# Attention as one list of batches of four groups, and a front with zeros multiplied first, norms and correlation rows by tile and another order of splits

## The chip, the cores and the metric

The kernel runs on one core of a Trainium2 chip. The metric is the time of one execution on the device in microseconds (us). Three executions of the kernel before were timed, and one was profiled. All operands are float32; products that need the precision are made of three matmuls of a high and a low part.

## The reference, cut to what matters

x is 3072x128, adj 3072x3072. What the change touches:

```python
corr = hidden @ hidden.T
corr = corr / jnp.linalg.norm(corr, axis=1, keepdims=True)
f = (A_Global + corr) @ h0 @ w_hf.T
f0, f1 = jnp.split(f, 2, axis=-1)
x = h2 + jax.nn.relu(f0 + h1) * f1
for b in range(2):                       # two blocks, two heads of 64
    q, k, v = (split_heads(x @ w[b].T) for w in (wq, wk, wv))
    score = jnp.tanh(jnp.einsum('hnd,hmd->hnm', q, k))
    att = jnp.einsum('hnm,hmd->hnd', score, v)
    x = x + jax.nn.relu(merge(att) @ ffn_w[b].T + ffn_b[b])
```

Behind that come cosine similarities of all rows with a top 3 and a mix of neighbours, a layer norm, two Chebyshev graph layers with adj, and a last layer norm. The change does not touch these.

## The kernel before

Nodes are handled in 6 tiles of 512 (TILES, TW), or 24 blocks of 128 (BLOCKS). One program per engine is written out by hand in its order; semaphores tie them together. TensorE is PE, VectorE DVE, ScalarE ACT, GpSimd POOL, SyncE SP.

**Preparation.** The correlation product is never formed: corr @ h0 is x times (the Gram matrix of x times w_h), in rows divided by the norm. PE makes the Gram matrix from the rows of x (L734), then for each tile h0 (`h0_of`, L743) and a product with 256 columns (`uc_of`, L752), of which half gives the squared norm with x (DVE, `norm_of`: product L1086, sum L1089) and half the rows of the correlation term (ACT, `corr_of`). POOL takes the inverse root for three tiles at once (L333) and scales their rows (L348). SP loads the rows of x, w_h and the columns of x in 256 KB pieces, then chunks of adj.

**Front pass.** A @ h0 goes over 6 tiles of 12 chunks of 128x1024 (512 KB). ACT rounds a chunk to a high part (`high_part`, L431), DVE subtracts it for the low part (`low_part`, L1069), and PE does six matmuls (`adj_chunk`, L709 to L711). There are six raw buffers (SP reloads one once the low part is made) and four of each part. In tile 0 PE turns the scaled correlation rows of all six tiles into columns, four transposes ahead of each of chunks 5 to 10 (L799), into banks 2 to 7, and ACT copies them to plane_y; tile 1 waits for all. In tiles 1 to 5 the gates, h2, keys and values of the tile before are done ahead of chunks 3, 6 and 9.

**Attention.** For each of 2 blocks and 6 tiles of queries there are 24 groups of 128 keys. `score` is six matmuls into two of six PSUM banks (three slots, SLOTS), ACT takes tanh of both heads at once (L532, 128x1024), and `weigh` multiplies it with the values into bank 6 (L829). PE takes 3 groups at a time, 8 batches a tile, the scores one batch ahead inside the tile; six buffers (PROBS) hold tanh. Bank 7 serves the side matmuls of the tile before: `feed`, `keys`, `values`, `y_to_rows`, `unit_to_columns` and the `queries` of the next, each before a given batch; ACT evacuates them behind given groups (`first`, `later`). DVE copies bank 6 to sum_stage (`att_of`) and makes low parts.

Of the kernel before, what the change touches and what calls it, by code (L numbers as in the profile page):

```python
# [23 lines left out]
P = 128  # L24
# [22 lines left out]
PROBS = 2 * SLOTS  # L47
BATCHES = BLOCKS // SLOTS
# [5 lines left out]
CREDIT = 1  # L54
KB = 1024
# [10 lines left out]
def gnn_kernel(nc, x_rows_d, x_cols_d, adj_t, w_h, w_hf, wq, wk, wv, ffn_w, ffn_b, cheb_w, cheb_b, out):  # L66
    with ExitStack() as ctx:
# [54 lines left out]
        def at(name, kb, width, dt=F32):  # L122
# [44 lines left out]
        gram_ready, gram_kept = sem("gram_ready"), sem("gram_kept")  # L167
# [36 lines left out]
            tanh_done: SLOTS, probs_used: PROBS, cos_kept: BANKS, index_done: 2, exp_done: 2,  # L204
# [118 lines left out]
        def _(pool):  # L323
# [14 lines left out]
            for half in range(2):  # L338
                pool.wait_ge(uc_summed, TILES // 2 * (half + 1))
                some = slice(BLOCKS // 2 * half, BLOCKS // 2 * (half + 1))  # L340
                inv_root(inv_norm[:, some], squares[:, some], BLOCKS // 2).then_inc(norm_kept, 1)

                pool.wait_ge(norm_kept, half + 1)
                pool.wait_ge(uc_kept, TILES // 2 * (half + 1))
                for t in range(TILES // 2 * half, TILES // 2 * (half + 1)):
                    part = cols(corr[:, t * TW:(t + 1) * TW])
                    scale = inv_norm[:, BPT * t:BPT * (t + 1)].unsqueeze(2).to_broadcast([P, BPT, P])
                    pool.tensor_tensor(out=part, in0=part, in1=scale, op=ALU.mult).then_inc(corr_scaled, 1)  # L348
# [80 lines left out]
        def _(act):  # L429
# [52 lines left out]

            weights = ((whf_s, w_hf), (wq_s, wq), (wk_s, wk), (wv_s, wv), (ffn_s, ffn_w), (ffnb_s, ffn_b),
                       (cheb_s, cheb_w), (chebb_s, cheb_b))
            for c in range(CHUNKS):
# [4 lines left out]
                for i in range(TILES):  # L490
                    if c == min(9 + i, CHUNKS - 1):
                        act.wait_ge(corr_turned, i + 1)
                        copy(plane_y[:, i * TW:(i + 1) * TW], bank(2 + i)).then_inc(corr_kept, 1)
            with act.Fori(1, TILES) as t:
                for c in range(CHUNKS):
# [5 lines left out]
                    if c == 11:  # L501
                        kv0_of(t - 1)

# [32 lines left out]
            for b in range(LAYERS):  # L536
# [3 lines left out]
                def first(g):  # L540
                    f = last_tile[b]
                    if b == 0 and g == 5:
                        last_gate_of(f)
                    if b == 0 and g == 14:
                        k_hi_of(0, TILES - 1, f + 3)
                    if b == 1 and g == 5:
                        relu_of(0, TILES - 1, f)
                    if b == 1 and g == 11:
                        k_hi_of(1, TILES - 1, f + 1)
                    if g == 20:  # L550
# [4 lines left out]
                def tile_t(t):  # L555
                    f = job_f(b, t - 1)

                    def later(g):
                        if g == 5:
                            relu_of(b, t - 1, f)  # L560
                        if b == 0 and g == 11:
                            k_hi_of(1, t - 1, f + 1)
                        if b == 1 and g == 17:
                            unit_hi_of(t - 1, f + 2)
                        if g == 20 and not isinstance(t, int):
                            q_hi_of(t + 1, f + 3)
                        if g == 20 and isinstance(t, int) and b == 0:
# [131 lines left out]
        def _(pe):  # L699
# [29 lines left out]

            for j in range(BLOCKS):  # L730
# [57 lines left out]

            front = (h0_hi, h0_lo, hi_front, lo_front)
            pe.wait_ge(h0_kept, TILES)  # L790
            pe.wait_ge(ident_set, 2)
            for c in range(CHUNKS):
                i = c - 5
                if 0 <= i < TILES:

                    pe.wait_ge(uc_kept, TILES)
                    pe.wait_ge(corr_scaled, i + 1)
                    for q in range(BPT):
                        mm = pe.transpose(bank(2 + i)[:, q * P:(q + 1) * P], corr[:, (BPT * i + q) * P:(BPT * i + q + 1) * P], ident[:, :])  # L799
# [695 lines left out]
```

## Time and profile before

| | us |
|---|---|
| median of 3 runs | 1345.80 |
| lowest, highest | 1343.89, 1346.44 |
| the profiled execution | 1345.22 |
| its span, first to last instruction | 1343.5 |
| PE busy in the span | 1254.0 (93%) |
| ACT, DVE, POOL busy | 859.0, 745.3, 192.5 |

Busy time counts the instructions that an engine works on, and matmuls of one engine overlap at their ends; so the time from one start to the next is the better price of a matmul. Idle time of an engine counts only where a later instruction of the chain that ends last had to wait for it. The chain is 79% PE. The program has three parts: preparation and front pass to 161 us, attention to about 694 us, and the rest.

### The profile page before, as it was taken

Reading aid. Unit: us, or ns where it says so; the run is one execution under the profiler, and the core shown is the slowest. Engines: PE = TensorE matmul, PEld = TensorE weight load, DVE = VectorE, ACT = ScalarE, POOL = GpSimd, SP = SyncE. Lnnn points to the kernel's source line nnn. Section 1 sums busy time; section 2 is a strip of 40 time slices with the busy share of each in tenths; the row PEclk is TensorE's granted clock in tenths of the full one; section 3 lists DMA queues with packets and bytes.
Section 4 is the critical chain, followed back from the end, with each engine's and each line's share of the span. In section 5 each row is a group of like instructions: output and inputs, shape, how many; then the busy total and the mean of one; then the engine's idle time right before and its main releaser. Section 6 shows DMA issues by size and latency. Waiting matters only on the chain.

```text
span 1343.5 us, 18642 instructions
## 1 busy us (share of the span) xinstructions
PE 1254.0 (93%) x6098; PEld 809.2 (60%) x6098; DVE 745.3 (55%) x823; ACT 859.0 (64%) x1027; POOL 192.5 (14%) x249
## 2 busy tenths in 40 slices
PE   8999999999999999999988776569999999999996
PEld 7777644444444444444446554427887778888774
DVE  4887501000100010111119999988888898888996
ACT  3776555546555555555559887716777777777673
POOL 2200000000000000000003588860000000000332
PEclk9999999999999999999999888879999999999998
DMA  6988300000001000000005000049998889999883
GB/s 212 329 290 297 128 0 1 0 1 0 1 0 48 1 9 0 9 8 9 9 1 217 28 25 26 23 129 321 333 325 301 310 304 327 340 335 323 308 318 120
DMA packets 58481, 193.84 MB, mean 144 GB/s; under 512 B 7424, under 2 KB 11264, under 8 KB 58304
## 3 DMA queue, kind: packets, MB, share of 16 engines
q1 hardware_dynamic: 54432, 184.51, 39.0%
q0 software_dynamic: 2704, 6.03, 1.5%
q10 hardware_dynamic: 1296, 2.62, 0.6%
q8 instruction: 33, 0.54, 0.2%
q14 instruction: 16, 0.13, 0.0%
HBM read 189.99 MB, written 3.15 MB: 144 GB/s over the span
## 4 chain that ended last, share of the span: by engine, by line
PE 79%; DVE 9%; POOL 7%; issue 3%; DMA 2%; ACT 1%; POOLq 0%; DVEq 0%; SPq 0%; ACTq 0%
PE ps L829 19%; PE ps L822 17%; PE ps L709 11%; PE ps L711 11%; PE ps L710 11%; DVE top_i L1318 3%; DVE top_v L1316 3%; POOL gather L381 3%; POOL plane_x L401 1%; POOL exp_stage L396 1%; PE ps L726 1%; PE ps L870 1%; PE ps L838 1%; DMA raw_cheb<-in_adj_t 1%; PE ps L1004 1%
## 5 line engine op out<-in xcount | busy, mean ns | idle before, releaser
L532 ACT ACTIVATE probs<-ps 128x1024 f32<-128x1024 f32 x288 | 272.9, 1029 | 208.6 <-PE ps L822 208.6
L431 ACT ACTIVATE hi_cheb<-raw_cheb 128x1024 fp32r<-128x1024 f32 x253 | 266.3, 1059 | 99.8 <-PE ps L711 67.9
L1069 DVE TENSOR_TENSOR lo_cheb<-raw_cheb,hi_cheb 128x1024 fp32r<-128x1024 f32 x253 | 308.1, 1243 | 38.7 <-ACT hi_cheb L431 32.8
L829 PE MATMUL ps<-probs,v_rows 128*64 128x512 f32 x1152 | 265.7, 600 | 0.0
L829 PEld LDWEIGHTS ps<-probs,v_rows 128*64 128x64 f32 x1152 | 75.2, 136 | 150.9 <-issue 118.6
L822 PE MATMUL ps<-q_hi,k_hi 64*128 64x512 f32 x576 | 125.2, 431 | 1.5 <-DVE q_lo L1069 1.5
L709 PE MATMUL ps<-hi_cheb,a_hi 128*128 128x512 f32 x288 | 118.4, 411 | 0.1
L822 PE MATMUL ps<-q_lo,k_hi 64*128 64x512 f32 x576 | 113.6, 390 | 0.0
L822 PE MATMUL ps<-q_hi,k_lo 64*128 64x512 f32 x576 | 113.5, 390 | 0.0
L711 PE MATMUL ps<-hi_cheb,a_lo 128*128 128x512 f32 x288 | 112.7, 391 | 0.0
L710 PE MATMUL ps<-lo_cheb,a_hi 128*128 128x512 f32 x288 | 112.5, 391 | 0.0
L971 PE MATMUL ps<-unit_hi,block_split 128*128 128x512 f32 x144 | 66.2, 460 | 45.9 <-ACT cos_rows L431 43.1
L333 POOL TENSOR_TENSOR inv_norm<-squares,half_power 128x4 f32 (+1 forms) x8 | 11.5, 1439 | 677.7 <-DVE squares L1182 654.3
L822 PEld LDWEIGHTS ps<-q_hi,k_hi 64*128 64x128 f32 x576 | 54.1, 184 | 86.7 <-issue 65.8
L709 PE MATMUL ps<-hi_cheb,z_hi 128*128 128x512 f32 x264 | 104.9, 397 | 0.2 <-DVE lo_cheb L1069 0.2
L711 PE MATMUL ps<-hi_cheb,z_lo 128*128 128x512 f32 x264 | 103.1, 390 | 0.0
L710 PE MATMUL ps<-lo_cheb,z_hi 128*128 128x512 f32 x264 | 103.0, 390 | 0.0
L1069 DVE TENSOR_TENSOR lo_front<-raw_front,hi_front 128x1024 fp32r<-128x1024 f32 x72 | 89.2, 1266 | 21.5 <-ACT hi_front L431 20.7
L431 ACT ACTIVATE hi_front<-raw_front 128x1024 fp32r<-128x1024 f32 x72 | 75.5, 1058 | 26.3 <-PE ps L711 23.8
L431 ACT ACTIVATE cos_rows<-ps 128x512 f32<-128x512 f32 x144 | 74.0, 633 | 20.2 <-DVE top_i L1318 9.7
L1316 DVE MAX8 top_v<-cos_rows 128x8 f32<-128x3072 f32 x24 | 80.4, 3350 | 1.5 <-ACT cos_rows L431 1.4
L1318 DVE FIND_INDEX8 top_i<-top_v,cos_rows 128x8 uint32<-128x3072 f32 x24 | 80.4, 3352 | 0.0
(161 smaller groups left out, 1779.0 us busy)
## 6 DMA issues: line engine op xcount, KB each, us to landing
raw_cheb<-in_adj_t SPq DMA_DIRECT2D x264, 512.0 KB, 5.2
raw_front<-in_adj_t SPq DMA_DIRECT2D x72, 512.0 KB, 4.9
adj_kept<-in_adj_t SPq DMA_DIRECT2D x6, 512.0 KB, 10.1
x_rows_s<-in_x_rows SPq DMA_DIRECT2D x6, 256.0 KB, 4.7
plane_x<-in_x_cols SPq DMA_DIRECT2D x6, 256.0 KB, 5.7
plane_x<-in_x_rows ACTq DMA_DIRECT2D x1, 1536.0 KB, 6.4
y_scratch<-y_rows SPq DMA_DIRECT2D x6, 256.0 KB, 2.6
out_rows<-out_stage POOLq DMA_DIRECT2D x5, 256.0 KB, 4.6
```

The lines of the kernel that those rows point to most:

```text
L381: pool.indirect_dma_start(gather[:, (j % GATHERS) * TOP + k, :], None, y_dram[:, :], bass.IndirectOffsetOnAxis(ap=top_i[:, j * 8 + k:j * 8 ...
L431: return act.activation(dst, src, ACT.Copy)
L532: act.activation(probs[g % PROBS], ps[:, HEADS * s * TW:HEADS * (s + 1) * TW], ACT.Tanh).then_inc(tanh_done, 1)
L709: pe.matmul(dst, zh[:, zj], hi[:, part], start=(j == 0), stop=False)
L710: pe.matmul(dst, zh[:, zj], lo[:, part], start=False, stop=False)
L711: mm = pe.matmul(dst, zl[:, zj], hi[:, part], start=False, stop=(j == BLOCKS - 1))
L822: mm = pe.matmul(bank(HEADS * (g % SLOTS) + h), k[half, g * P:(g + 1) * P], q[half, t * TW:(t + 1) * TW], start=(i == 0), stop=(i == len(t ...
L829: mm = pe.matmul(bank(6)[h * DH:(h + 1) * DH, :], v_rows[b][:, g * P + h * DH:g * P + (h + 1) * DH], probs[g % PROBS][:, h * TW:(h + 1) * TW],
L971: pe.matmul(dst, hi, unit_hi[:, nodes], start=True, stop=False)
L1069: return dve.tensor_tensor(out=dst, in0=a, in1=b.bitcast(F32), op=ALU.subtract)
L1316: dve.max(top, cos_rows[j % 2][:, :]).then_inc(top_done, 1)
L1318: dve.max_index(top_i[:, j * 8:(j + 1) * 8], top, cos_rows[j % 2][:, :]).then_inc(index_done, 1)
```

## The change

- PE multiplies a cleared 128x512 buffer twice (WARM) before the rows of x have landed; DVE clears it.
- The product for the norms is written over the rows of x; their sum (`norm_sum_of`) moves from the preparation to chunk 4 of each tile. POOL takes root and scaling tile by tile in a loop, into turn_stage. PE turns one tile (`corr_to_columns`) ahead of chunk 8 of each tile, always into bank 6, and ACT copies it behind chunk 11. `agg_of` waits for its own tile's copy.
- h0's high and low parts are made three tiles ahead instead of two, and behind the step of the tile in hand.
- Chunk 0 of tile 0 waits for all copies of the correlation rows; before, that was ahead of chunk 5.
- Attention: batches of 4 groups, 6 a tile, 8 tanh buffers. All 72 batches of both blocks stand in one list, and scores run one batch ahead across tiles and blocks. Side jobs stand at new places: ACT's behind groups 7, 15 and 19.

```diff
-PROBS = 2 * SLOTS
-BATCHES = BLOCKS // SLOTS
+BATCH = 4
+PROBS = 2 * BATCH
+BATCHES = BLOCKS // BATCH
+WARM = 2
...
POOL
-            for half in range(2):
-                pool.wait_ge(uc_summed, TILES // 2 * (half + 1))
-                some = slice(BLOCKS // 2 * half, BLOCKS // 2 * (half + 1))
-                inv_root(inv_norm[:, some], squares[:, some], BLOCKS // 2).then_inc(norm_kept, 1)
...
+            with pool.Fori(0, TILES) as t:
+                pool.wait_ge(uc_summed, t + 1)
+                rows = bass.ds(t * BPT, BPT)
+                inv_root(inv_norm[:, rows], squares[:, rows], BPT).then_inc(norm_kept, 1)
+
+                pool.wait_ge(norm_kept, t + 1)
+                pool.wait_ge(uc_kept, TILES)
+                pool.wait_ge(corr_turned, CREDIT + t)
+                scale = inv_norm[:, rows].unsqueeze(2).to_broadcast([P, BPT, P])
+                pool.tensor_tensor(out=cols(turn_stage[:, :]), in0=cols(corr[:, tile(t)]), in1=scale,
+                                   op=ALU.mult).then_inc(corr_scaled, 1)
...
ACT
+            h0_hi_of(2)
             for g in range(TILES):
-                if g + 2 < TILES:
-                    h0_hi_of(g + 2)
                 corr_of(g)
+                if g + 3 < TILES:
+                    h0_hi_of(g + 3)
                 if g >= 2:
                     high_part(0, 0, g - 2, hi_front)
...
+            def corr_cols_of(tau):
+                act.wait_ge(corr_turned, CREDIT + tau + 1)
+                copy(plane_y[:, tile(tau)], bank(6)).then_inc(corr_kept, 1)
...
-                for i in range(TILES):
-                    if c == min(9 + i, CHUNKS - 1):
-                        act.wait_ge(corr_turned, i + 1)
-                        copy(plane_y[:, i * TW:(i + 1) * TW], bank(2 + i)).then_inc(corr_kept, 1)
+                if c == CHUNKS - 1:
+                    corr_cols_of(0)
...
                     if c == 11:
                         kv0_of(t - 1)
+                        corr_cols_of(t)
...
PE
+            pe.wait_ge(warm_set, 1)
+            for i in range(WARM):
+                pe.matmul(bank(7), turn_stage[:, 0:P], turn_stage[:, :], start=True, stop=True)
...
+            def corr_to_columns(tau):
+                pe.wait_ge(corr_scaled, tau + 1)
+                pe.wait_ge(corr_kept, tau + CREDIT)
+                turn(bank(6), turn_stage).then_inc(corr_turned, 1)
...
             pe.wait_ge(h0_kept, TILES)
+            pe.wait_ge(uc_kept, TILES)
...
             for c in range(CHUNKS):
-                i = c - 5
-                if 0 <= i < TILES:
...
+                if c == 8:
+                    corr_to_columns(0)
                 adj_chunk(0, 0, c, *front)
-            pe.wait_ge(corr_kept, TILES)
...
+                    if c == 8:
+                        corr_to_columns(t)
...
+            batches = [(b, t, k) for b in range(LAYERS) for t in range(TILES) for k in range(BATCHES)]
+            queries(0, 0, 0)
+            pe.wait_ge(side_done, first_q[0] + 1)
+            score_batch(0, 0, 0)
+            for i, (b, t, k) in enumerate(batches):
+                jobs_before_scores(b, t, k)
+                if i + 1 < len(batches):
+                    b1, t1, k1 = batches[i + 1]
+                    if k1 == 0:
+                        pe.wait_ge(side_done, job_f(b1, t1 - 1) if t1 else first_q[b1] + 1)
+                    score_batch(b1, t1, k1)
+                if k == 0:
+                    pe.wait_ge(att_kept, CREDIT + TILES * b + t)
+                jobs_before_weighing(b, t, k)
+                weigh_batch(b, t, k)
...
DVE
+            dve.memset(turn_stage[:, :], 0.0).then_inc(warm_set, 1)
             h0_lo_of(0)
             h0_lo_of(1)
+            h0_lo_of(2)
             for g in range(TILES):
-                if g + 2 < TILES:
-                    h0_lo_of(g + 2)
                 norm_of(g)
+                if g + 3 < TILES:
+                    h0_lo_of(g + 3)
...
+            def norm_sum_of(tau):
+                dve.tensor_reduce(squares[:, bass.ds(BPT * tau, BPT)], cols(x_rows_s[:, tile(tau)]), AX_X,
+                                  ALU.add).then_inc(uc_summed, 1)
```

In the list, `jobs_before_scores` holds the feed (k = 1) and the queries (k = 4) of every tile, `jobs_before_weighing` the keys or y_to_rows (k = 2) and the values or unit_to_columns (k = 3); tile 0 of block 0 has its last gate, f1 and h2 at k = 1 and 2.

## Rows read from the trace of the kernel before

**Rows 1.** Stretches: length, busy PE, PEld, DVE, ACT, POOL, granted clock, DMA share, GB/s

```profile
12.00:29.10 17.10, 16.26 (x100) 14.55 (x99) 11.16 (x16) 7.98 (x14) 4.74 (x3) 1.00 0.45 178
29.10:56.80 27.70, 24.35 (x116) 19.21 (x115) 24.13 (x21) 20.63 (x24) 10.82 (x6) 1.00 0.91 315
56.80:160.90 104.10, 104.05 (x433) 77.98 (x432) 78.31 (x75) 67.48 (x74) 0.00 (x0) 1.00 0.75 259
164.30:700.00 535.70, 533.67 (x3058) 252.28 (x3059) 57.10 (x89) 294.96 (x330) 5.03 (x5) 1.00 0.02 6
```

**Rows 2.** Timeline of PE in attention: start, us, engine, line, shapes, records, idle before

```profile
237.39 0.50 PE L822 MATMUL ps<-q_hi,k_hi 64*128 64x512 f32 x2
...
239.66 2.80 PE L829 MATMUL ps<-probs,v_rows 128*64 128x512 f32 x12
242.39 0.51 PE L822 MATMUL ps<-q_hi,k_hi 64*128 64x512 f32 x2
...
250.73 5.37 PE L829 MATMUL ps<-probs,v_rows 128*64 128x512 f32 x24
256.03 0.51 PE L822 MATMUL ps<-q_hi,k_hi 64*128 64x512 f32 x2
...
258.23 0.40 PE L822 MATMUL ps<-q_hi,k_hi 64*128 64x512 f32 x2
...
260.85 1.51 PE L829 MATMUL ps<-probs,v_rows 128*64 128x512 f32 x6
```

**Rows 3.** Timeline of ACT at the same start of a tile

```profile
257.05 5.61 ACT L532 ACTIVATE probs<-ps 128x1024 f32<-128x1024 f32 x6 [4.72 <-PE ps L822]
```

**Rows 4.** Timeline of the weight loads there, the fourth group's

```profile
258.12 0.19 PEld L822 LDWEIGHTS ps<-q_hi,k_hi 64*128 64x128 f32 x2 [0.16 <-ACT probs L532]
```

**Rows 5.** Timeline of SP and PE at the program's start

```profile
0.87 2.77 SPq L291 DMA_DIRECT2D x_rows_s<-in_x_rows  x6
3.63 8.55 PE L734 MATMUL ps<-x_rows_s 128*128 128x128 f32 x48 [3.63 <-DMA x_rows_s<-in_x_rows]
```

**Rows 6.** Stretches of the Gram matmuls, columns as in rows 1

```profile
3.60:9.20 5.60, 5.57 (x26) 5.57 (x27) 0.00 (x0) 0.00 (x0) 0.00 (x0) 1.00 0.99 331
9.50:12.00 2.50, 2.50 (x23) 2.50 (x22) 0.00 (x0) 0.00 (x0) 0.00 (x0) 1.00 1.06 404
```

**Rows 7.** Timeline of PE and ACT in tiles 0 and 1 of the front pass

```profile
34.26 0.50 PE L709 MATMUL ps<-hi_front,h_hi 128*128 128x512 f32 x1 [0.79 <-DVE lo_front L1069]
...
52.61 0.49 PE L709 MATMUL ps<-hi_front,h_hi 128*128 128x512 f32 x1 [1.61 <-DVE lo_front L1069]
...
56.84 1.02 PE L770 MATMUL ps<-plane_x,wh_s 128*128 x2
...
48.28 0.60 ACT L431 ACTIVATE plane_y<-ps 128x512 f32<-128x512 f32 x1 [1.24 <-PE ps L799]
```

**Rows 8.** Timeline of PE in tile 0: transposes of two successive tiles

```profile
38.49 0.60 PE L799 MATMUL ps<-ident,corr 128*128 128x128 f32 x4
...
40.32 0.60 PE L799 MATMUL ps<-ident,corr 128*128 128x128 f32 x4
```

**Rows 9.** Timeline of POOL and DVE in the front pass

```profile
36.41 6.07 POOL L348 TENSOR_TENSOR corr<-corr,inv_norm 128x512 f32<-128x512 f32 x3
...
37.54 2.06 DVE L1069 TENSOR_TENSOR lo_front<-raw_front,hi_front 128x1024 fp32r<-128x1024 f32 x1
...
62.10 1.23 DVE L1069 TENSOR_TENSOR lo_front<-raw_front,hi_front 128x1024 fp32r<-128x1024 f32 x1 [1.79 <-ACT hi_front L431]
```

**Rows 10.** Stretch with columns as in rows 1, and timeline of ACT in it

```profile
34.00:54.00 20.00, 18.14 (x90) 14.73 (x91) 16.55 (x13) 15.32 (x18) 8.40 (x4) 1.00 0.98 353
...
51.69 1.06 ACT L431 ACTIVATE hi_front<-raw_front 128x1024 fp32r<-128x1024 f32 x1 [0.92 <-DMA raw_front<-in_adj_t]
```

**Rows 11.** Timeline of PE and DVE in block 1, tile 1 of attention

```profile
493.91 0.66 PE L726 MATMUL ps<-ident,y_stage 128*128 128x128 f32 x4
...
498.47 0.69 DVE L1188 TENSOR_TENSOR turn_stage<-y_rows,inv_norm 128x512 f32 x1 [1.34 <-POOL inv_norm L333]
```

More of the change, by code:

```diff
@@ L541, in first @@
                     f = last_tile[b]
[L542 removed]
+                    if b == 0 and g == 7:
                         last_gate_of(f)
[L544 removed]
+                    if b == 0 and g == 15:
                         k_hi_of(0, TILES - 1, f + 3)
[L546 removed]
+                    if b == 1 and g == 7:
                         relu_of(0, TILES - 1, f)
[L548 removed]
+                    if b == 1 and g == 15:
                         k_hi_of(1, TILES - 1, f + 1)
[L550 removed]
+                    if g == 19:
                         q_hi_of(1, second_q[b])
@@ new lines, in score_batch, with weigh_batch, jobs_before_scores @@
+            def score_batch(b, t, k):
+                for g in range(k * BATCH, (k + 1) * BATCH):
+                    score(b, t, g)
+            def weigh_batch(b, t, k):
+                for g in range(k * BATCH, (k + 1) * BATCH):
+                    weigh(b, t, g)
+            def jobs_before_scores(b, t, k):
+                if t == 0:
+                    f = last_tile[b]
+                    if b == 0 and k == 1:
+                        last_gate(f)
+                    if b == 0 and k == 2:
+                        last_h2(f + 2)
+                    if b == 1 and k == 1:
+                        feed(0, TILES - 1, f)
+                    if k == 4:
+                        pe.wait_ge(side_done, second_q[b])
+                        queries(b, 1, second_q[b])
+                else:
+                    f = job_f(b, t - 1)
+                    if k == 1:
+                        feed(b, t - 1, f)
+                    if k == 4 and t < TILES - 1:
+                        queries(b, t + 1, f + 3)
+                    if k == 4 and t == TILES - 1 and b == 0:
+                        queries(1, 0, first_q[1])
@@ new lines, in jobs_before_weighing @@
+            def jobs_before_weighing(b, t, k):
+                if t == 0:
+                    f = last_tile[b]
+                    if b == 0 and k == 1:
+                        last_f1(f + 1)
+                    if k == 2:
+                        keys(b, f + (3 if b == 0 else 1))
+                    if k == 3:
+                        values(b, f + (4 if b == 0 else 2))
+                else:
+                    f = job_f(b, t - 1)
+                    if b == 0 and k == 2:
+                        keys(1, f + 1)
+                    if b == 1 and k == 2:
+                        y_to_rows(f + 1)
+                    if b == 0 and k == 3:
+                        values(1, f + 2)
+                    if b == 1 and k == 3:
+                        unit_to_columns(t - 1, f + 2)
```

107 lines of the change are left out of this document (15 added, 92 removed).

## The prediction

> **What bounds the kernel now.** I read the view of stretches first, because the change touches only the first 700 of 1343.5 us [rows 1]. The reader is to see two stretches there in which TensorE (PE) is as good as never idle: the front pass after its start (104.05 of 104.10 us) and the attention (533.67 of 535.70 us). In such a stretch only PE's own instruction time, and what lies between its runs of like matmuls, is worth anything; ACT is busy 294.96 of 535.70 us and DVE 57.10. The first two stretches, the preparation (12 to 29.1 us) and tile 0 of the front pass (29.1 to 56.8 us), have 0.84 and 3.35 us of idle PE. I then read PE's instructions in order of time, in the attention first [rows 2], since what repeats there repeats 72 or 96 times, and ACT's and the weight loads' beside them [rows 3, 4]. After that came the start [rows 5, 6], the front [rows 7 to 10] and the side work [rows 11].
>
> **Attention, what is removed.** Before, a tile of 24 groups goes in 8 batches of 3. Scores run one batch ahead of the weighing, but only within a tile: its first two score batches stand together, and so do its last two weighing batches. So a tile has 7 runs of scores (six of 3 groups, one of 6) and 7 of weighing (likewise). [rows 2] prices them by start times. A score run of 3 takes 239.66 - 237.39 = 2.27 us, a weighing run of 3 242.39 - 239.66 = 2.73 us, a weighing run of 6 256.03 - 250.73 = 5.30 us. Hence a weighing group costs (5.30 - 2.73) / 3 = 0.857 us and each weighing run 0.16 us extra. Scores of one group: the three groups from 256.03 to 258.23 take 2.20 us, of which 0.11 is the start after a change of kind (the fourth group, at 258.23, has no such start); so 0.69 us for a group, and 2.27 - 3 x 0.69 = 0.20 us extra for a run. A pair of runs thus costs 0.36 us over its groups. The six groups of scores at a tile's start take 260.85 - 256.03 = 4.82 us where 6 x 0.69 + 0.20 = 4.34 would do: 0.48 us lost, since the scores have three PSUM slots, and from the fifth group on they come at ACT's pace, (5.61 - 1.03) / 5 = 0.92 us a tanh [rows 3].
>
> A tile before: 6 x 2.27 + 4.82 + 6 x 2.73 + 5.30 = 40.12 us without its side matmuls; 12 tiles are 481.4 us. After, there are 72 batches of 4 in one list: one score run of 8 groups at the very start, 70 pairs of runs of 4, one weighing run of 8 at the very end. A score run of 4 is 2.27 + 0.69 = 2.96, a weighing run of 4 is 2.73 + 0.857 = 3.59, a pair 6.55 us. The first run of 8 is 4.82 + 2 x 0.92 = 6.66 us (still at ACT's pace), the last 5.30 + 2 x 0.857 = 7.01. Sum 6.66 + 70 x 6.55 + 7.01 = 472.2 us. **Attention: -9.2 us.** The side matmuls (feed, keys, values, queries and so on) are the same ones; they only stand at other boundaries between runs, each of them in place of a change of kind as before, so I take them at no change.
>
> **What could take it back there.** The new thing is a fourth score group in each run: it needs the slot of the first, so it waits for a tanh of its own run (before, that happened 12 times, now 71). The rows show this very case at the start of a tile. The run starts at 256.03 [rows 2], its first tanh at 257.05 [rows 3], and the weight load of the fourth group is released at 258.12, after 0.16 us of idle [rows 4]. Its matmul starts at 258.23, as if there had been no wait. So the price is 0.0 us, with a margin of about 0.1 us that is already used up. Bounds: nothing below, as the group can't start before the one ahead of it; above, the 0.23 us by which the fifth group is late at ACT's pace (0.92 - 0.69). I take 0, because the row is exactly this situation. Other waits have cover. The row sum copy att_kept has a score run of 2.96 us before the weighing that needs the bank. ACT has 4 x 0.92 us plus one side job in a pair of 6.55 us. The longest side chain is the one from rows of y (493.91) to the scaled unit rows (498.47 + 0.69), 5.25 us [rows 11]; its next matmul is now 0.6 + 3.59 + 2.96 = 7.15 us behind, so 1.9 us of cover are left.
>
> **Start.** Records of the Gram matmuls come every 5.60 / 26 = 215 ns until 9.2 us and every 2.50 / 23 = 109 ns from 9.5 us [rows 6]: with 2 x 128 columns a record, that is the 1.2 and the 2.4 GHz level (the granted clock's column reads 1.00 in both, so it is read from the spacing). PE had worked since 3.63 us [rows 5], 5.6 us, when it rose, and the 24 matmuls end at about 12.0. Now DVE clears a 128x512 buffer, at about 0.7 us for an operation of that size [rows 11], from about 0.9 us, when the first DMA is issued [rows 5], and PE multiplies it twice. A 128x512 f32 matmul is 2048 columns, 1.7 us at the low level, so the zeros last from about 1.6 to 5.0 us and hold the Gram matmuls back by 1.4 us. If the clock rises as long after the first work as before, at 7.2 us, the 24 matmuls take 5.2 x 0.43 + 18.8 x 0.22 = 6.4 us and end at 11.4 instead of 12.0: **-0.65 us**. Bounds: it rises at 9.4 as before (5.0 + 10.3 x 0.43 + 13.7 x 0.22 = 12.4: +0.4), or at 6 us (-1.2).
>
> **Preparation.** DVE loses the sums (six, out of the way to later tiles), ACT copies the last h0 tile ahead of the first split, so a wait before the last of PE's L752 matmuls goes, one part of the 0.84 us. Before, tile 0 starts at 29.1 [rows 1], waits for the splits of chunks 1 and 2, and is in step from 34.26 [rows 7]. After, chunk 0 waits for the last copy of the correlation rows too, a new wait. Counted without the gain at the start, L752 ends some 0.5 us sooner, at 28.6; the product of the last tile on DVE comes behind a split (29.9), the copy on ACT behind that, so chunk 0 starts at 30.6. In that time DVE and ACT make the splits of chunks 1 to 3, and the chunks follow without a gap: chunk 2 at 30.6 + 2 x 1.37 + 0.1 = 33.4 (a chunk is (56.84 - 52.61 - 0.11) / 3 = 1.37 us). That is 0.85 us ahead of before.
>
> **Tile 0.** Before, ACT held back the first split of tile 1 for the copies of turned correlation tiles ([rows 7]: the last at 48.28, waiting for PE's transposes), and PE waited 1.61 us, with the tail of its last matmul about 1.75, before 52.61. Now one copy stands there, so this goes. The transposes of a tile cost 40.32 - 38.49 - 1.37 = 0.46 us [rows 8]; there are six before and after, five now stand in later tiles at chunk 8 and cost the same there. POOL's scaling, 2 us a tile beside the splits, also spreads out. Without another limit the front gains 0.65 + 0.85 + 1.75 + about 0.3 of small rests (56.84 - 34.26 is 0.3 more than 13 chunks, six transposes and the 1.75) = 3.6 us. Next is the DMA: from 34 to 54 us it was at 0.98 of its time and 353 GB/s, and a chunk of 0.52 MB takes 1.49 us at that rate, against 1.37 that PE wants; ACT waited 0.92 us for one at 51.69 [rows 10]. The full stream begins with the split of chunk 2, which frees a buffer: it ended just ahead of 34.26 and now ends at about 30.5, and the later splits gain a little more with less of POOL beside them, so the stream is some 3.9 us sooner, while PE wants that chunk 3.6 us plus the 5 x 0.46 us of moved transposes sooner, with 1 us in hand: it comes 0.9 us late. 3.6 less 0.9 is 2.7. **Front: -2.7 us** with the start in it; bounds -4.3 (faster clock, no late chunk) and 0 (no gain from the clock, and the DMA gives back all of the 1.75 us). The moved sum (0.7 us of DVE) and copy (0.6 us of ACT) in later tiles lie in DVE's idle time of 1.79 us before a split [rows 9] and in ACT's; I take 0, at most 0.3 us in each of 5 tiles where the first split of the next tile is only some 0.9 us early (an estimate from the order of ACT's work there).
>
> POOL's scaling and DVE's split slow each other: three scalings take 6.07 us, and a split then 2.06 us instead of 1.23 [rows 9]. The Trainium skill (SBUF — State Buffer, "The single rule") says that VectorE and GpSimd share one port pair as an exclusive lock, and counts a DVE tensor_tensor with two SBUF inputs against a GpSimd operation that reads; this speaks against moving the scaling next to the splits of every tile. The slowdown in the row agrees with a conflict. If in each of five tiles DVE stood still for the whole scaling (2.0 us) and the root (DVE waits 1.34 for a like one, [rows 11]), on top of the sum (0.7), that would be 4.0 us against 1.79 of idle time: 2.2 late, 5 x 2.2 = 11 us at most, and a sum of 1344 instead of 1333. DVE's splits are however two to three chunks ahead of PE there, and six scalings stood beside splits or products before as well, so this stays a rival with a small chance.
>
> **Sum.** The profiled execution took 1345.22 us, 1.72 us more than its span, and is 0.58 us under the median of the three runs, 1345.80. 1345.2 - 9.2 - 2.7 = **1333.3 us**. Everything behind the attention starts earlier by the same amount and waits for nothing that doesn't shift.
>
> **Rivals.** (1) The front gives nothing: the zeros delay the Gram matmuls, the new wait and the DMA eat the rest; 1345.2 - 9.2 = 1336.0. For it: the saturated DMA. Chance 0.12. (2) The fourth group misses its margin a little, 0.1 us in each of 70 runs, as a matmul that waits starts with a bare weight load (0.11 us): -11.9 + 7.0, 1340.3. Chance 0.10. (3) The port conflict delays the splits in the later tiles, by 5 us of the 11: 1338. Chance 0.03. (4) The other side: the three slots bind in every run, so that each fourth group comes at ACT's pace, 0.23 us late, 70 x 0.23 = 16.1 us: 1345.2 - 11.9 + 16.1 = 1349.4. It loses by more than 0.2% once a fourth group is over 0.21 us late. Against it stands [rows 4], the same sequence without a delay. Chance 0.04. (5) The change doesn't do what it says, the boundary waits of tiles come back as others (a side chain that is late): about 1345, chance 0.03.
>
> **How the numbers follow.** The forecast has 0.68. About 0.2% (2.7 us) is what a measurement of this kernel can tell from no change. Faster by more: 0.68 + 0.12 + 0.10 + 0.03 = 0.93; same 0.03; slower 0.04. The forecast's own range is 1330.5 to 1336; the 80% range takes in rivals 1 and 3 and most of 2: 1330 to 1340.
>
> **What would show it.** In the profile after: PE's score runs of 4 at 2.96 us and weighing runs of 4 at 3.59 us, one pair right behind another across tiles; the fourth group 2.2 us after the first (2.3 or more: rival 2 or 4). The Gram matmuls should end at 11.4 us, chunk 0 follow a wait for the correlation copy, and the gap of 1.61 us become a smaller one whose releaser is a DMA behind ACT. The front pass should end some 2.7 us sooner, and the attention be 9.2 us shorter. The forecast is wrong if the fourth group waits, or if splits come late in tiles 1 to 5.

## The result: 1337.3 us, and the attention alone accounts for it

The changed kernel takes 1337.34 us, median of 5 runs (1336.77 to 1339.25), against 1345.69 (1343.52 to 1346.44) in 5 runs of the kernel before. The ratio is 0.9946, 95% interval 0.9931 to 0.9960, or 7.3 us less (5.4 to 9.3); it is estimated from all the runs, while the two medians lie 8.35 us apart. That is inside the predicted range and outside the forecast's own range of 1330.5 to 1336. The profiled execution took 1338.33 us with a span of 1336.6, 6.9 us below that of before (1345.22, 1343.5).

The page of the changed kernel, its first part (busy time, share of the span and instructions of each engine):

```profile
PE 1250.6 (94%) x6102; PEld 810.7 (61%) x6102; DVE 742.8 (56%) x824; ACT 858.9 (64%) x1027; POOL 199.7 (15%) x253
```

This tells nothing of where 7 us went. The stretches do, if they are cut at events instead of at round times: from the attention's first score matmul to the first matmul of the feed behind the attention, and from there to the end. The columns are those of [rows 1]. The kernel before:

```profile
164.31:694.85 530.54, 529.74 (x3043) 249.60 (x3043) 55.72 (x87) 292.29 (x323) 5.03 (x5) 1.00 0.02 6
694.85:1343.50 648.65, 570.14 (x2362) 439.21 (x2362) 574.60 (x624) 468.77 (x590) 171.24 (x229) 0.95 0.65 229
```

The changed kernel, and two short stretches that come up below:

```profile
164.09:686.90 522.81, 522.02 (x3042) 250.06 (x3043) 55.67 (x87) 292.12 (x323) 5.04 (x5) 1.00 0.02 6
686.90:1336.60 649.70, 573.22 (x2362) 440.64 (x2362) 574.80 (x624) 469.08 (x590) 171.17 (x229) 0.95 0.66 228
...
46.00:49.00 3.00, 0.55 (x2) 0.48 (x3) 1.64 (x2) 2.11 (x2) 0.00 (x0) 0.99 1.02 415
49.00:52.00 3.00, 3.00 (x8) 2.30 (x7) 1.41 (x2) 0.99 (x1) 0.00 (x0) 0.50 1.01 403
```

The attention is 530.54 - 522.81 = 7.73 us shorter. It begins at 164.09 instead of 164.31: everything ahead of it, for which 2.7 us were forecast, gave 0.22. The last part, which the change does not touch, is 1.05 longer, and -7.73 - 0.22 + 1.05 is the 6.9 of the span. That 1.05 is no effect of the change: over the kernels below, the same part took from 647.6 to 655.7 us.

**The attention's pairs.** PE in order of time at a place like [rows 2], and at the front's start (start, us, engine, line, shapes, records, idle before), in the changed kernel:

```profile
1.59 3.44 PE L738 MATMUL ps<-turn_stage 128*128 128x512 f32 x4 [1.59 <-DVE turn_stage L1087]
4.86 5.52 PE L743 MATMUL ps<-x_rows_s 128*128 128x128 f32 x48
...
12.78 1.13 PE L752 MATMUL ps<-wh_s,plane_x 128*128 128x128 f32 x8 [0.39 <-DVE h_lo L1069]
...
28.42 0.47 PE L715 MATMUL ps<-hi_front,h_hi 128*128 128x512 f32 x1 [1.47 <-issue]
...
48.45 0.49 PE L715 MATMUL ps<-hi_front,h_hi 128*128 128x512 f32 x1 [2.93 <-DMA chebb_s<-in_cheb_b]
...
54.27 1.02 PE L779 MATMUL ps<-plane_x,wh_s 128*128 x2
...
251.53 0.50 PE L832 MATMUL ps<-q_hi,k_hi 64*128 64x512 f32 x2
...
253.69 0.42 PE L832 MATMUL ps<-q_hi,k_hi 64*128 64x512 f32 x2
253.95 0.39 PE L832 MATMUL ps<-q_lo,k_hi 64*128 64x512 f32 x2
...
254.50 3.65 PE L839 MATMUL ps<-probs,v_rows 128*64 128x512 f32 x16
258.09 0.50 PE L832 MATMUL ps<-q_hi,k_hi 64*128 64x512 f32 x2
```

A run of 4 score groups takes 254.50 - 251.53 = 2.97 us (forecast 2.96), a weighing run of 4 258.09 - 254.50 = 3.59 (forecast 3.59), and a pair 6.56 (forecast 6.55). The fourth group begins at 253.69, and its second product comes 0.26 us later, where products in a row come 0.23 apart.

**The front.** Its line in the same fence is the one at 48.45: ahead of chunk 0 of tile 1, PE stands still for 2.93 us, where it stood 1.61 before [rows 7]. The releaser is not DVE's split any more but a DMA, that of `chebb_s`, the last of the eight weights that ACT loads in tile 0. The front, piece by piece, from the starts of PE's instructions in both traces:

| piece | before | after | change |
|---|---|---|---|
| start to the third h0 tile (L752 at 12.78) | 14.58 | 12.78 | -1.80 |
| to chunk 0 of tile 0 | 14.53 | 15.64 | +1.11 |
| to chunk 0 of tile 1 | 23.50 | 20.03 | -3.47 |
| to the first gate (three chunks) | 4.23 | 5.82 | +1.59 |
| to the attention | 107.47 | 109.82 | +2.35 |

The five moved transposes, 0.46 us each, account for 2.3 us of the third line and return in the last. So the start gave 1.80 us and tile 0 about 1.2; the new wait ahead of chunk 0 and three slow chunks took 2.70 of these 3.0 away again, and the gap between the tiles grew where it should have gone.

### The profile page after: what moved, and what is told of

It is laid out like the page before. It is cut to its first block, busy times and chain, and to the rows that moved or that the text cites. A ratio compares the mean times of both kernels' runs of the same rounds, so it can differ in the third digit from the quotient of the medians.

```text
span 1336.6 us, 18719 instructions
## 1 busy us (share of the span) xinstructions
PE 1250.6 (94%) x6102; PEld 810.7 (61%) x6102; DVE 742.8 (56%) x824; ACT 858.9 (64%) x1027; POOL 199.7 (15%) x253
## 4 chain that ended last, share of the span: by engine, by line
PE 79%; DVE 8%; POOL 7%; DMA 3%; issue 2%; ACT 1%; POOLq 0%; SPq 0%; DVEq 0%; ACTq 0%
PE ps L839 19%; PE ps L832 16%; PE ps L715 11%; PE ps L717 11%; PE ps L716 11%; DVE top_i L1325 3%; DVE top_v L1323 3%; POOL gather L383 3%; DMA raw_cheb<-in_adj_t 1%; POOL plane_x L403 1%; PE ps L732 1%; POOL exp_stage L398 1%; PE ps L880 1%; PE ps L848 1%; PE ps L761 1%
## 5 line engine op out<-in xcount | busy, mean ns | idle before, releaser
L839 PE MATMUL ps<-probs,v_rows 128*64 128x512 f32 x1152 | 262.9, 598 | 0.0
L335 POOL TENSOR_TENSOR inv_norm<-squares,half_power 128x4 f32 x12 | 21.3, 1776 | 661.5 <-DVE squares L1189 540.9
L1065 DVE TENSOR_SCALAR sum_stage<-ps 128x512 f32<-128x512 f32 x12 | 8.3, 691 | 139.4 <-PE ps L839 139.4
```

The lines of the kernel that those rows point to most:

```text
L839: mm = pe.matmul(bank(6)[h * DH:(h + 1) * DH, :], v_rows[b][:, g * P + h * DH:g * P + (h + 1) * DH], probs[g % PROBS][:, h * TW:(h + 1) * TW],
```

## Experiments

The theory drawn from these traces: the attention gives all of the gain, and the front's is held by the wait for the weight loads (`pe.wait_ge(loaded, 16 * 8)` ahead of the tile loop). The rivals: DMA's rate or the splits hold the front; or its parts each give something and the zeros or the new wait take it.

Times are medians of 5 to 12 runs, and of 2 for e10. The ratios are to runs of the kernel before that were timed together with the experiment: their median is 1345.72 us for e1 to e4, 1345.04 for e5 to e8 and 1344.88 for e9 and e10, which ran on another chip. A difference between two medians of five or six runs is known to about 1.5 us.

### Each half alone

e1 is the kernel before with the attention's part of the change, e2 the changed kernel with the attention of before.

```diff
 e1 (on the kernel before)
-PROBS = 2 * SLOTS
-BATCHES = BLOCKS // SLOTS
+BATCH = 4
+PROBS = 2 * BATCH
+BATCHES = BLOCKS // BATCH
...
+            batches = [(b, t, k) for b in range(LAYERS) for t in range(TILES) for k in range(BATCHES)]
```

> Only the attention of the change (one list, batches of four, its side jobs' places, eight tanh buffers); the front is the one of before. Theory A (the attention made nearly all of the gain, the front gave only 0.2 us of start time, 164.31 to 164.09): the attention takes 522.0 us from its first score to the end of its last weighing, as in the profile after, and the whole kernel about 1345.7 - 7.7 = 1338.0. Rival B (the front gained its 2.7 us and later work lost it): attention alone stays at 1345.7 - 9.2 + 2.7 or above, that is over 1339.

> Only the front of the change; attention is the one of before. Theory A: the front ends 0.2 us sooner, so 1345.5, not to be told from before (within 1 us). In its trace PE waits some 2.9 us before chunk 0 of tile 1, and its matmuls then come at the low level for some 3 us. Rival B (the forecast's term): 1343.0.

e1: 1338.33 us, ratio 0.9945 (0.9932 to 0.9957). e2: 1345.48 us, ratio 1.0001 (0.9992 to 1.0010). The attention alone is as good as the whole change, the front alone is no change at all. The stretch of the attention agrees: 522.57 us in e1, 530.36 in e2. PE at the start of tile 1 in e1:

```profile
51.90 0.49 PE L710 MATMUL ps<-hi_front,h_hi 128*128 128x512 f32 x1 [1.05 <-DMA chebb_s<-in_cheb_b]
```

and in e2:

```profile
48.91 0.49 PE L714 MATMUL ps<-hi_front,h_hi 128*128 128x512 f32 x1 [2.79 <-DMA chebb_s<-in_cheb_b]
```

e1 has the front of before, hardly a us sooner, and its gap is put down to the weight load. The same gap was DVE's in [rows 7]. So the row of before, on which the forecast rested, has to be read again. DVE and ACT's queue in the kernel before:

```profile
49.86 2.36 DVE L1069 TENSOR_TENSOR lo_front<-raw_front,hi_front 128x1024 fp32r<-128x1024 f32 x2 [2.89 <-ACT hi_front L431]
...
44.26 0.34 ACTq L489 DMA_DIRECT2D chebb_s<-in_cheb_b  x1
...
DMA to landing us min/median/max: 7.8/7.8/7.8
```

The split that chunk 0 needs was done after half of those 2.36 us, at about 51.0, and PE came at 52.61 - 1.61 = 51.00. The weight load was issued at 44.26 and landed 7.8 us later, at about 52.1. The gap of 1.61 us was the wait for that load, which came last; DVE's was over. After the change:

```profile
40.00 0.33 ACTq L496 DMA_DIRECT2D chebb_s<-in_cheb_b  x1
...
DMA to landing us min/median/max: 8.1/8.1/8.1
```

PE is at the wait 5.48 us sooner (48.45 - 2.93 = 45.52), but the issue, which stands behind ACT's split of the last chunk of tile 0, only 4.26 us sooner, and 8.1 us pass again until the load of 1 KB has landed, while raw chunks keep the DMA at 1.02 of its time in the stretch from 46 to 49 us. So the gap grew by 1.3 us.

### The wait taken off the path

e3 moves the wait to where the weights are first used. e4 leaves the wait in place and has SP issue the loads, right behind the first raw chunks, which find their buffers free (RAWS of them), so that they are ahead of the full stream.

```diff
 e3
-            pe.wait_ge(loaded, 16 * 8)
             with pe.Fori(1, TILES) as t:
                 for c in range(CHUNKS):
                     if c == 3:
+                        pe.wait_ge(loaded, 16 * 8)
                         gate_of(t - 1)
...
 e4
+                if n_pass == 0:
+                    for c in range(CHUNKS):
+                        load(0, 0, c)
+                        if c == RAWS - 1:
+                            for dst, src in weights:
+                                sp.dma_start(dst[:, :], src).then_inc(loaded, 16)
...
-                    dst, src = weights[c - SPLITS]
-                    act.dma_start(dst[:, :], src).then_inc(loaded, 16)
```

> The changed kernel, but PE waits for the weights' loads ahead of the first gate (before chunk 3 of a tile) and not ahead of chunk 0 of tile 1. Theory A (the wait before tile 1 is for the last of eight small weight loads, which lands at 48.4 us, and it costs 2.9 us and then 1.4 us of low clock): PE goes on at once, is then short of chunk 2 of tile 1 by 0.5 us or so (raw chunks land late, DMA near 100%), and the front ends about 4.3 us sooner: attention starts near 159.8, whole kernel 1337.3 - 4.3 = 1333.0. Rival C (the raw chunks were as late as the weights, the DMA sets the pace): the gap only moves by a chunk or two, and the kernel stays within 1 us of 1337.3.

> The changed kernel, but SP issues the eight weight loads right behind the first six chunks of adj, when the DMA is about to fall idle (19 to 28 us); PE's wait stays where it is. Theory A: the weights have landed by 25 us, the wait is met, and 1.05 MB less stands in the stretch in which the DMA is full, so raw chunks of tile 1 land up to 2.9 us sooner: no gap before tile 1, attention starts near 159.3, whole kernel 1332.5 to 1333. Rival C: raw chunks are late anyway by the number of chunks wanted, and less than 2 us is gained: over 1335.

e3: 1335.38 us, ratio 0.9922 (0.9909 to 0.9935). e4: 1336.52 us, 0.9935 (0.9923 to 0.9947). PE in e3, and ACT's split of chunk 2 of tile 1:

```profile
49.42 0.50 PE L715 MATMUL ps<-hi_front,h_hi 128*128 128x512 f32 x1 [0.25 <-DVE lo_front L1069]
...
47.05 1.06 ACT L433 ACTIVATE hi_front<-raw_front 128x1024 fp32r<-128x1024 f32 x1 [1.50 <-DMA raw_front<-in_adj_t]
...
51.55 1.12 PE L779 MATMUL ps<-plane_x,wh_s 128*128 x2 [0.47 <-DVE sum_stage L1104]
...
161.46 0.50 PE L832 MATMUL ps<-q_hi,k_hi 64*128 64x512 f32 x2 [1.48 <-DVE q_lo L1069]
```

and in e4:

```profile
29.86 0.47 PE L719 MATMUL ps<-hi_front,h_hi 128*128 128x512 f32 x1 [1.47 <-issue]
...
50.84 1.02 PE L783 MATMUL ps<-plane_x,wh_s 128*128 x2
...
160.67 0.50 PE L836 MATMUL ps<-q_hi,k_hi 64*128 64x512 f32 x2 [1.48 <-DVE q_lo L1073]
```

From chunk 0 to the first gate the changed kernel takes 54.27 - 28.42 = 25.85 us, e4 20.98 and e3 22.18. That is 4.87 and 3.67 us: the wait of 2.93, and the slow three chunks. From chunk 0 to the attention it is 135.67, 130.81 and 132.09. Chunk 0 of tile 1 follows without a gap in both. So PE's wait for the weight loads held the front of the changed kernel. What was hidden behind it shows in e3: its 49.42 is chunk 2 of tile 1, whose raw chunk ACT had waited 1.50 us for, and PE waits 0.25 us there and 0.47 at the gate. e4, which also takes the loads' 1.05 MB out of the full stream, has neither wait and is 1.20 us shorter to the gate. So the DMA's rate comes next, with about 1.2 us. The medians, 1336.52 and 1335.38, are 0.8 and 2.0 us below 1337.34 (1.5 and 3.2 by the ratios). e3's front ends 2.6 us sooner in its trace than that of the changed kernel, which the times bear out; e4's ends 3.4 us sooner, and they give back less. In e4 a part of the difference is seen. Its start was 1.4 us later (chunk 0 at 29.86, with the same instructions ahead of it), and its attention took 523.57 us, 0.8 more, with a low granted clock at its start:

```profile
162.00:164.00 2.00, 2.00 (x12) 1.52 (x12) 0.00 (x0) 1.74 (x2) 0.00 (x0) 0.50 0.03 8
164.00:166.00 2.00, 2.00 (x18) 1.64 (x16) 0.00 (x0) 1.74 (x3) 0.00 (x0) 0.87 0.00 0
```

### Early loads in the kernel before

If the gap of before was the loads' too, e4's edit must take it there as well.

```diff
 e9 (on the kernel before)
+                        if c == RAWS - 1:
+                            for dst, src in weights:
+                                sp.dma_start(dst[:, :], src).then_inc(loaded, 16)
...
-                    dst, src = weights[c - SPLITS]
-                    act.dma_start(dst[:, :], src).then_inc(loaded, 16)
```

> The kernel before, with one edit: SP issues the eight weight loads right behind the first six chunks of adj instead of ACT beside chunks 4 to 11. Theory (the wait of 1.61 us ahead of 52.61 in the kernel before was also for the last weight load, issued at 44.3 and landed 7.8 us later at about 52.4, and not for the split that the row names): the split of the first chunk of tile 1 is done at about 51.1, PE goes on there, the gap shrinks to 0.1 to 0.3 us, the first gate comes at about 55.3 instead of 56.84, and attention starts 1.5 us sooner. Rival (the forecast's reading: ACT's and DVE's split, held back by the copies of the turned correlation tiles, is what PE waits for): the gap stays at 1.6 us, whatever the loads do.

e9: 1345.47 us, ratio 1.0004 (0.9995 to 1.0013). PE in it:

```profile
50.57 0.49 PE L713 MATMUL ps<-hi_front,h_hi 128*128 128x512 f32 x1 [0.22 <-DVE lo_front L1073]
...
162.26 0.80 PE L826 MATMUL ps<-q_hi,k_hi 64*128 64x512 f32 x2 [1.48 <-DVE q_lo L1073]
```

The gap is 0.22 us instead of 1.61: the cause named above holds for the kernel before. (The edit also takes the loads' bytes out of the stream; but the split for chunk 0 was done at about 51.0 already, when PE came.) The time from chunk 0 to the attention falls by 1.41 us (135.20 to 133.79). The measured time does not fall with it: 1345.47 us against 1344.88 for the kernel before beside it. In the profiled execution 0.9 us went at once: its attention took 531.41 us, with the same low clock in its first microseconds as e4. Whether that holds for all 11 runs can't be seen, since only one of them has a trace.

### The remaining waits, and the best version

e8 has e3's and e4's edits and moves the new wait for the correlation copies to where their bank is needed.

```diff
 e8 (besides e3 and e4)
-            pe.wait_ge(uc_kept, TILES)
             pe.wait_ge(ident_set, 2)
             for c in range(CHUNKS):
                 if c == 8:
+                    pe.wait_ge(uc_kept, TILES)
                     corr_to_columns(0)
```

> The changed kernel with the weight loads issued early by SP, PE's wait for them ahead of the first gate, and PE's wait for the copies of the correlation rows moved from chunk 0 to chunk 8 of tile 0. Theory: chunk 0 starts 1.4 us sooner after the last product (the 1.47 us of idle goes), nothing stops PE in tiles 0 and 1, attention starts 1.4 us sooner than with the early loads alone (relative to the start of the third h0 tile, 160.67 - 14.21 = 146.5, so 145.1), kernel 1335.1. Rival (the DMA, near 100% from 40 us on, is the next limit): PE waits for splits in tile 0 or 1 and less than 0.5 us is left.

e8: 1333.47 us, ratio 0.9916 (0.9901 to 0.9931), the fastest of all and 3.9 us below the changed kernel. PE and ACT in it:

```profile
26.68 0.58 PE L719 MATMUL ps<-hi_front,h_hi 128*128 128x512 f32 x1
...
48.83 1.12 PE L783 MATMUL ps<-plane_x,wh_s 128*128 x2 [0.89 <-DVE sum_stage L1108]
...
158.74 0.80 PE L836 MATMUL ps<-q_hi,k_hi 64*128 64x512 f32 x2 [1.48 <-DVE q_lo L1073]
...
45.64 1.06 ACT L441 ACTIVATE hi_front<-raw_front 128x1024 fp32r<-128x1024 f32 x1 [1.64 <-DMA raw_front<-in_adj_t]
```

The 1.47 us ahead of chunk 0 are gone. From the third h0 tile (12.86) to the attention it is 145.88 us, 146.46 in e4 and 151.31 in the changed kernel, so the moved wait gives only 0.58 of its 1.4 us: the rest is now a wait of 0.89 at the gate, for a sum on DVE. That sum stands behind the low part of chunk 3 on DVE, and ACT waits 1.64 us for the raw chunk. ACT waits as long in the changed kernel (1.64 us, ahead of chunk 2 at 46.20), but there PE's own gap covers it. This is the limit that the forecast named as next; it holds PE in e3 and in e8.

### The zeros

e5 takes the cleared buffer, PE's wait for it and the two matmuls out.

```diff
 e5
-            pe.wait_ge(warm_set, 1)
-            for i in range(WARM):
-                pe.matmul(bank(7), turn_stage[:, 0:P], turn_stage[:, :], start=True, stop=True)
...
-            dve.memset(turn_stage[:, :], 0.0).then_inc(warm_set, 1)
```

> The changed kernel without the two matmuls of zeros and without the clearing of their buffer. Four profiles with the zeros have the third h0 tile at 12.78, 13.42, 13.72 and 14.21 us, two without at 14.42 and 14.58; so the zeros give 0.2 to 1.8 us, by where the rise of the clock falls, 1.0 us in the mean. Theory: without them the third h0 tile starts at 14.5 and the kernel takes 1337.3 + 1.0 = 1338.3, with the wait before tile 1 unchanged at 2.9 us as it moves with the rest. Rival (the zeros give nothing because the weight loads set the time of tile 1): 1337.3.

e5: 1337.41 us, ratio 0.9945 (0.9929 to 0.9961), not to be told from 1337.34. Its PE:

```profile
14.61 1.13 PE L749 MATMUL ps<-wh_s,plane_x 128*128 128x128 f32 x8 [0.39 <-DVE h_lo L1066]
...
49.78 0.49 PE L715 MATMUL ps<-hi_front,h_hi 128*128 128x512 f32 x1 [2.44 <-DMA chebb_s<-in_cheb_b]
```

Without zeros the third h0 tile begins at 14.61 (in the four traces without them 13.93 to 14.61, mean 14.39), with them at 12.78 (in eight traces 12.78 to 14.21, mean 13.23). The zeros so give 1.16 us at the start, on the mean of traces. The time does not show it, and it need not. It is under what five or six runs can tell here, and half a us of it goes into the gap at tile 1, 2.44 us here and 2.93 with the zeros. The attention begins at 165.41 us here and at 164.09 with them.

### The list and the batch of four

e6 keeps batches of three and scores a tile's first batch during the last weighing of the tile before; e7 keeps batches of four but starts each tile anew.

```diff
 e7
-                if i + 1 < len(batches):
-                    b1, t1, k1 = batches[i + 1]
...
-                    score_batch(b1, t1, k1)
+                if k + 1 < BATCHES:
+                    score_batch(b, t, k + 1)
```

> The front of the change; attention with batches of three groups, six buffers and the side jobs where they were before, but the scores of the next tile's first batch stand ahead of the last weighing of a tile (one list). Theory (each run costs 0.36 us over its groups a pair, a tile's double run of six costs 10.12 us where two pairs of three cost 10.00): 96 batches are 4.82 + 94 x 5.00 + 5.30 = 480.1 us against 481.4, so 1.3 us less than the same front with the old attention (1345.5): 1344.2, attention 529.1 us to the first side matmul behind it. Rival (the gain was the lost 0.48 us at the starts of 11 tiles, whatever the batch): 1340.

> The changed kernel with batches of four, but tile by tile: the first scores of a tile stand behind the last weighing of the tile before. Theory (same prices): a tile is 6.63 (eight score groups at ACT's pace) + 4 x 6.57 + 7.09 = 40.0 us, 12 tiles 480.0: the attention is only 1.4 us shorter than before, the kernel 1345.7 - 1.4 - 0.7 for the front = 1343.6. Rival (fewer changes between scores and weighing are the gain, the list adds little): 84 pairs before against 60 here would be 24 x 0.36 = 8.6 us less, 1337.

e6: 1344.61 us, ratio 0.9992 (0.9981 to 1.0002); its attention takes 528.99 us. e7: 1344.01 us, 0.9995 (0.9984 to 1.0006); 529.08 us. Each alone saves some 1.5 us of the attention, where both together save 7.7. A pair of runs of three in e6 (PE in order of time):

```profile
252.50 0.49 PE L831 MATMUL ps<-q_hi,k_hi 64*128 64x512 f32 x2
...
254.78 2.79 PE L838 MATMUL ps<-probs,v_rows 128*64 128x512 f32 x12
257.50 0.50 PE L831 MATMUL ps<-q_hi,k_hi 64*128 64x512 f32 x2
```

A boundary between tiles in e7:

```profile
205.58 7.09 PE L839 MATMUL ps<-probs,v_rows 128*64 128x512 f32 x32
212.60 0.50 PE L832 MATMUL ps<-q_hi,k_hi 64*128 64x512 f32 x2
...
215.60 0.50 PE L832 MATMUL ps<-q_hi,k_hi 64*128 64x512 f32 x2
...
218.34 0.50 PE L832 MATMUL ps<-q_hi,k_hi 64*128 64x512 f32 x2
219.24 3.65 PE L839 MATMUL ps<-probs,v_rows 128*64 128x512 f32 x16
```

e6's pair is 5.00 us, so a tile has 8 of them, 40.0, against the 40.12 that the prediction counted before: the list removes the slow double run at the tile's start (0.48 us lost) but adds a pair's 0.36. e7's boundary has a score run of 8 in 219.24 - 212.60 = 6.64 us, of which the last four come every 0.91 us ((218.34 - 215.60) / 3): at ACT's pace, once a tile. With the list this happens once in all.

### ACT's pace and the fourth group

The attention gave 7.7 us and not 9.2. If the missing part is the fourth group's narrow margin against the tanh of the first, a shorter tanh must give it back. e10 takes the tanh over 960 of its 1024 columns and clears the rest of `probs` once; the last 64 columns of each group's tanh are left out.

```diff
 e10
-                    act.activation(probs[g % PROBS], ps[:, HEADS * s * TW:HEADS * (s + 1) * TW], ACT.Tanh)
+                    act.activation(probs[g % PROBS][:, 0:960], ps[:, HEADS * s * TW:HEADS * s * TW + 960], ACT.Tanh)
```

> The changed kernel, with tanh over 960 of the 1024 columns; the last 64 queries of each tile get zero probabilities in the second head, so this part of the computation is left out. ACT's pace becomes about 0.87 us a group instead of 0.92, and PE's work stays the same. Theory (the 1.5 us by which the attention fell short of the forecast are the fourth group's wait for its slot, about 0.02 us in each of 70 runs): the wait goes, attention shrinks from 522.8 to about 521.1 us, of which 0.2 is the faster first run. Rival (the 0.02 us belong to longer runs of matmuls and not to the slot): 522.5.

e10: 1335.94 us (2 runs), ratio 0.9936 (0.9918 to 0.9954); 978 ns a tanh instead of 1030. Its attention takes 521.45 us, 1.36 less, of which 0.23 is the first run of eight. PE in it:

```profile
251.19 0.50 PE L832 MATMUL ps<-q_hi,k_hi 64*128 64x512 f32 x2
...
254.13 3.65 PE L839 MATMUL ps<-probs,v_rows 128*64 128x512 f32 x16
```

The score run of four is 2.94 us there and 2.97 in the changed kernel; in the mean of all 70 runs it is 2.974 and 2.989. The waits of the weight loads in the attention (line, releaser, us in total, times, longest), the changed kernel:

```profile
PEld ps L832 <- ACT probs L538: 13.8, 75, 0.4
```

and e10:

```profile
PEld ps L832 <- ACT probs L538: 1.3, 4, 0.3
```

75 waits fell to 4, 71 of them for 1.1 us of PE. So the wait of the fourth group costs 0.016 us in each of 70 runs, 1.1 us, and its weight load hides the rest of each wait (13.8 us in total).

## Why the prediction was right and wrong

The time lies in the predicted range of 1330 to 1340 us, but 4.0 us above the forecast of 1333.3: 1.5 us are missing in the attention and 2.5 in the front. The range holds because it was drawn wide enough for the rivals; the forecast's front is not what happened.

**The attention, right with a term mis-sized.** Runs of four at 2.97 and 3.59 us, one pair behind another across tiles, and the run of eight at 6.63 (forecast 6.66) are as the steps had them, and the mechanism is that of the forecast. "The price is 0.0 us" of the fourth group was 0.016 us, 70 times, or 1.1 us (e10). The price of a score group was also rounded down: (2.20 - 0.11) / 3 is 0.697 and not 0.69, and 0.007 us in 70 runs are another 0.5. With both the forecast of 9.2 becomes 7.6, and 7.73 was measured. The rivals that priced it at 0.1 and 0.23 us fell: [rows 4] had shown the right case, read 0.02 us too coarsely.

**The front, wrong.** The step that failed is the one of tile 0: "ACT held back the first split of tile 1 for the copies of turned correlation tiles ... and PE waited 1.61 us ... Now one copy stands there, so this goes." The row's releaser was believed, DVE's split, and the code's own wait at that place, for eight weight loads, was not weighed. PE waited for the last of these both before (e1, e9) and after. The wait grew to 2.93 us. By the forecast's steps chunk 0 of tile 1 was due at 52.61 - 3.6 + 0.9 - 2.3 (transposes) = 47.6 and the first gate at 51.8; they came at 48.45 and 54.27. So of the 2.5 us that the front fell short of 2.7, the load's arrival is 0.8, and the rest is the second effect of the gap: the three chunks behind it took 5.82 us instead of 4.23. In this sum the better start, 1.15 us more than forecast, hides a part of the wait, and that is luck: against e4, which has no gap there, the gap and the slow chunks cost 4.87 us.

**Terms that missed beside it.** The start gave 1.80 us and not 0.65: the Gram matmuls begin at 4.86 (forecast 5.0) and 48 records take 5.52 us, 115 ns each, so the clock was at its 2.4 GHz level from their beginning, not from 7.2 us on. Its spread among the traces (12.78 to 14.21) leaves 0.65 within reach, but the mean is 1.16. The wait for the correlation copies ended at 28.42 and not at about 30, at a price of 1.47 us; most of the difference is the better start. The DMA's 0.9 us lay hidden under the loads' wait. Where that wait is moved and the loads stay in the stream (e3), a late raw chunk costs about 1.2 us, so the term was nearly right. By the forecast's steps the front from chunk 0 on was to be 3.5 us shorter than before; without the loads' wait it is 3.1 shorter in e3 (135.20 to 132.09) and 4.4 in e4 (130.81).

**The rivals.** Nearest by number is the port conflict (1338, chance 0.03), by luck: PE waits for nothing in tiles 1 to 5 behind the gap of 2.93 us. "The front gives nothing" (1336.0, chance 0.12) is what happened, as 1345.2 - 0.2 - 7.7 = 1337.3, but not for its reasons: the new wait took part (1.11 us), while the zeros helped and the DMA's rate was hidden. As for the port, one scaling with splits beside it and one without in the changed kernel, and at the end four splits in a row without a scaling, in e9:

```profile
35.34 2.12 POOL L349 TENSOR_TENSOR turn_stage<-corr,inv_norm 128x512 f32 x1 [0.19 <-POOL inv_norm L335]
...
33.05 7.76 DVE L1069 TENSOR_TENSOR lo_front<-raw_front,hi_front 128x1024 fp32r<-128x1024 f32 x6
...
80.75 1.04 POOL L349 TENSOR_TENSOR turn_stage<-corr,inv_norm 128x512 f32 x1 [0.18 <-POOL inv_norm L335]
...
49.20 4.63 DVE L1073 TENSOR_TENSOR lo_front<-raw_front,hi_front 128x1024 fp32r<-128x1024 f32 x4 [2.88 <-ACT hi_front L439]
```

Splits in a row come (4.63 - 1.22) / 3 = 1.14 us apart, so six alone would take 6.9 us; with the scaling among them they take 7.76, 0.9 us more. The scaling takes 2.12 us instead of the 1.04 that it takes where splits are out of its way. So each of the two delays the other by about what the other needs alone, as if they took turns. The rival let DVE stand still for 2.0 us a scaling, but these have the scaling's own wait in them: the price is about 1 us, and once only, since the scaling at 80.75 falls into idle time of DVE, like those of the later tiles. The Trainium skill (SBUF — State Buffer, "The single rule") has the shared port as an exclusive lock, and the trace agrees.

## What to carry to other kernels

- A gap's releaser in the profile is one of the waits that stand there. Before a gap is written off as gone, list every wait in the code at that place and find for each when it was met; a small DMA issued late, beside a saturated stream, is easily the last, though its bytes are nothing.
- A wait for all of several loads belongs at the first use of the data, and the loads ahead of the stream. Here that and one more moved wait were worth 3.9 us, as against nothing that can be told from zero for the front's rework alone.
- The price of a change of kind is paid per run, and the price of a start at the slower engine's pace per tile: longer batches and a list across tiles only pay together.

## What the runs showed of the hardware

- A load of 1 KB, issued on ACT's queue while 512 KB chunks fill the DMA at 1.0 of its time, lands 6.9 to 8.2 us after its issue (nine traces). A load of 384 KB stands ahead of it on its own queue; which of the two holds it was not tested.
- A GpSimd product of 128x512 and a VectorE product of 128x1024 that overlap take 2.12 and 1.85 us, and 1.04 and 1.22 apart.
- Gaps of 2.17 to 3.31 us ahead of tile 1 (six traces: the changed kernel, e2, e5, e6, e10 and e7, whose gap the profile puts down to DVE and not to the load) were each followed by three chunks in 5.80 to 5.84 us, and in the changed kernel the granted clock is 0.50, the 1.2 GHz level, from 49 to 52 us. Behind gaps of 1.61 and 1.05 us (before, e1) the same chunks took 4.23. So in these six traces the gap cost 1.6 us beside its own length. That the clock's fall and not something else slowed the chunks is read from the stretch, not from an experiment.
- The two waits ahead of the attention, of about 0.84 and 1.48 us, are in every trace, but only in four of twelve (e4, e7, e8, e9) does a low granted clock follow. The attention is then 0.8 us longer in e4 and 0.3 in e8 than in the changed kernel, and 0.9 longer in e9 than before. With the start's spread this may be why fronts that end 3.4 and 5.4 us sooner in the traces of e4 and e8 than in that of the changed kernel show as 0.8 and 3.9 us in the medians. What decides between the two is left open.
